# Places and order of loads and evictions around five waits in an eight-core transformer block

## The edit

Five places are edited. (1) VectorE evicts the first value tile earlier in its order, between the pieces of the sixth x tile, and that tile's pieces all come before the second eviction of the fifth turned tile; TensorE turns the fifth tile one step later. (2) The pieces of the sixteenth x tile go to three buffers that are free before it, and only its last piece to the one used by the fourteenth tile; the counts of later users follow, and the rotary tables wait until the sixteenth tile is applied. (3) GpSimd issues the first key weight after 56 applied pieces instead of 62, and the fifth and sixth after 7 and 9 key groups instead of 2 and 4. (4) The second half of the first feed-forward weight block is issued at steps 3, 7, 11 and 15 of unit 32 on, instead of -8, -4, 0 and 4. (5) The norms of chunks 2 and 3 start at steps 50 and 60 instead of 44 and 54.

```diff
--- before.py
+++ after.py
@@ -40,7 +40,7 @@
 
 def ln2_base(c):
 
-    return 24 + 10 * c
+    return 24 + 10 * c + 6 * (c // 2)
 
 
 def ffn_upto(sg):
@@ -244,11 +244,14 @@
 
     def xplace(n):
 
+        if n == HALF - 1:
+            return [xp[0], xp[1], xp[3], xr[3]], [s_xp[0], s_xp[1], s_xp[3], s_x[4][3]], [1, 1, 1, 5]
         if n < HALF:
-            return xst[XSET[n]], s_x[XSET[n]], XSET[:n].count(XSET[n]) + 1
+            return xst[XSET[n]], s_x[XSET[n]], [XSET[:n].count(XSET[n]) + 1] * 4
+        k = (n - HALF) // 2 + 1
         if n % 2 == 0:
-            return xr, s_x[4], XSET.count(4) + (n - HALF) // 2 + 1
-        return xp, s_xp, (n - HALF) // 2 + 1
+            return xr, s_x[4], [k + 4, k + 4, k + 4, k + 5]
+        return xp, s_xp, [k + 1, k + 1, k, k + 1]
 
     def scale_of(n):
 
@@ -362,8 +365,9 @@
                 pe_vrow(t, j, 3)
             for jj in range(j + 1):
                 pe_v1(t, j, jj)
-                if j == 3 and jj >= 1:
-                    pe_turn(t, 4, jj - 1)
+                if j == 3 and jj >= 2:
+                    pe_turn(t, 4, jj - 2)
+        pe_turn(t, 4, 2)
         pe_turn(t, 4, 3)
         for a in range(4, 16):
             t.wait_ge(s_ve, a - 3)
@@ -758,7 +762,7 @@
 
     def dve_piece(v, n, q):
         x, landed, use = xplace(n)
-        v.wait_ge(landed[q], 16 * use)
+        v.wait_ge(landed[q], 16 * use[q])
         for c in (2 * q, 2 * q + 1):
             bs = v.bn_stats(stat[n % 2][:, c * 6:(c + 1) * 6], x[q][:, (c % 2) * 512:(c % 2) * 512 + 512])
         bs.then_inc(s_bs, 1)
@@ -868,13 +872,14 @@
         dve_nm(v, 4)
         dve_piece(v, 5, 0)
         dve_tevict(v, 4, 0)
+        dve_vevict(v, 0)
         dve_piece(v, 5, 1)
         dve_piece(v, 5, 2)
+        dve_piece(v, 5, 3)
         dve_tevict(v, 4, 2)
-        dve_piece(v, 5, 3)
         dve_nm(v, 5)
-        for a in range(3):
-            dve_vevict(v, a)
+        dve_vevict(v, 1)
+        dve_vevict(v, 2)
         dve_piece(v, 6, 0)
         dve_piece(v, 6, 1)
         for j in range(4, 16):
@@ -1092,10 +1097,11 @@
 
     def sp_x(y, n):
         row = 2048 + 128 * n
+        place, landed, _ = xplace(n)
         for q in range(4):
-            if n in XSET_AGAIN:
+            if n in XSET_AGAIN and (n < HALF - 1 or q == 3):
                 y.wait_ge(s_app, 4 * XSET_AGAIN[n] + q + 1)
-            y.dma_start(xst[XSET[n]][q][:], x_full[row:row + 128, 1024 * q:1024 * q + 1024]).then_inc(s_x[XSET[n]][q], 16)
+            y.dma_start(place[q][:], x_full[row:row + 128, 1024 * q:1024 * q + 1024]).then_inc(landed[q], 16)
 
     def sp_xown(y, j, q):
 
@@ -1121,6 +1127,8 @@
             y.wait_ge(s_app, 4 * 2 * HALF)
         elif m >= 2:
             y.wait_ge(s_kt, 4 * (klast(m - 2) + 1))
+        if m == 0:
+            y.wait_ge(s_app, 4 * HALF)
         y.dma_start(tabK[m % 2][:, 0, :], cs_k[:, c0:c0 + 512]).then_inc(s_tk[m % 2], 16)
         y.dma_start(tabK[m % 2][:, 1, :], ss_k[:, c0:c0 + 512]).then_inc(s_tk[m % 2], 16)
 
@@ -1255,7 +1263,7 @@
 
     def wf_step(w, k):
 
-        return 4 * k - 24 if w == 0 else SG0 + 64 * (w - 1) + 1 + 7 * k
+        return (4 * k - 24 if k < 4 else 4 * k - 13) if w == 0 else SG0 + 64 * (w - 1) + 1 + 7 * k
 
     def sp_wkeep(y, w):
 
@@ -1421,16 +1429,16 @@
         for c in range(4):
             g.wait_ge(s_x[XSET[c]][2], 16)
             pool_w(g, c, wv[c])
-        g.wait_ge(s_app, 62)
+        g.wait_ge(s_app, 56)
         pool_w(g, 4, wk[0])
         g.wait_ge(s_app, 64)
         pool_w(g, 5, wk[1])
         g.wait_ge(s_v, 16)
         pool_w(g, 0, wk[2])
         pool_w(g, 1, wk[3])
-        g.wait_ge(s_k, 2)
+        g.wait_ge(s_k, 7)
         pool_w(g, 2, wk[4])
-        g.wait_ge(s_k, 4)
+        g.wait_ge(s_k, 9)
         pool_w(g, 3, wk[5])
         g.wait_ge(s_k, 13)
         pool_w(g, 4, wk[6])
```

## What the kernel has to compute

```python
def layer(x):                       # x: 4 x 4096 x 4096, float32
    x = x + attention(layernorm(x)) # 32 query heads, 8 key/value heads, width 128, rotary positions
    x = x + ffn(layernorm(x))
    return x

def attention(x):
    q, k, v = rope(x @ wq + bq), rope(x @ wk + bk), x @ wv + bv
    k, v = repeat(k, 4), repeat(v, 4)
    return softmax(q @ k.T / sqrt(128)) @ v

def ffn(x):                         # 4096 -> 4096, with a low-rank term chosen by a gate, and a shared one
    return x @ kernel + bias + (x @ A_eff.T) @ B_eff.T + (x @ A_shared.T) @ B_shared.T
```

## Baseline

| | before |
|---|---|
| time of three runs | 4721.34, 5064.25, 5128.62 us |
| the profiled execution: its time / span of its slowest core | 4724.75 / 4723.2 us |
| spans of the eight cores in it | 4708.4 to 4723.2 us |
| granted TensorE clock of the eight cores | 0.995 to 0.997 |
| TensorE matmul busy | 4616.0 us, 98% of the span |
| ScalarE busy | 2602.3 us, 55% |
| VectorE busy | 1280.8 us, 27% |
| GpSimd busy | 177.5 us, 4% |
| chain that ended last | PE 93%, DMA 4%, issue 1%, DVE 1% |

### Its profile

The page is one execution under the profiler, slowest core; times in us unless marked ns, Lnnn a source line. Parts: engine busy times, 40 slices in busy tenths (PEclk is TensorE's granted clock), DMA queues, the critical chain, the costliest instruction groups (busy, mean ns, idle before and its releaser), DMA issues.

```text
span 4723.2 us, 91495 instructions; the slowest of 8 cores (4708.4 to 4723.2 us)
## 1 busy us (share of the span) xinstructions
PE 4616.0 (98%) x34784; PEld 2688.2 (57%) x35328; DVE 1280.8 (27%) x2507; ACT 2602.3 (55%) x2506; POOL 177.5 (4%) x256
## 2 busy tenths in 40 slices
PE   6999999999999999999999999999999999999998
PEld 5444554445555555555566666666666666666644
DVE  5444544313333333333240010140001140000410
ACT  5401530014444444444678888878888878888700
POOL 0000000000000000000000000000000000000011
PEclk9999999999999999999999999999999999999999
DMA  9934663325545555455666776744343543444655
GB/s 235 172 77 116 170 136 86 69 75 126 127 120 131 129 135 122 116 132 123 143 193 144 184 168 143 214 156 118 104 136 106 169 134 107 125 116 117 190 156 128
DMA packets 377745, 643.50 MB, mean 136 GB/s; under 512 B 69675, under 2 KB 251947, under 8 KB 359467
## 3 DMA queue, kind: packets, MB, share of 16 engines
q1 hardware_dynamic: 306093, 498.20, 34.2%
q0 software_dynamic: 36288, 130.04, 18.4%
q10 hardware_dynamic: 34944, 9.39, 1.0%
HBM read 602.76 MB, written 131.22 MB: 155 GB/s over the span
## 4 chain that ended last, share of the span: by engine, by line
PE 93%; DMA 4%; issue 1%; DVE 1%; ACT 0%; SPq 0%; ACTq 0%; DVEq 0%; POOL 0%; POOLq 0%
PE pO L480 19%; PE pF L443 19%; PE pF L541 18%; PE st L465 18%; PE st L351 9%; PE st L344 8%; DMA xt<-x_full 2%; DMA x1c<-out 1%; PE pF L314 1%; PE pF L548 1%; DMA bk_sb<-bkT 1%; DMA WS<-wv 0%; PE pF L512 0%; DVE stat L964 0%; PE pF L498 0%
## 5 line engine op out<-in xcount | busy, mean ns | idle before, releaser
L702 ACT ACTIVATE PT<-st,shift_b 128x1024 bf16<-128x1024 f32 x2048 | 2265.5, 1113 | 883.8 <-PE st L465 858.9
L480 PEld LDWEIGHTS pO<-vb,PT 128*128 128x128 bf16 x16384 | 1092.9, 98 | 463.4 <-issue 6.2
L480 PE MATMUL pO<-vb,PT 128*128 128x129 bf16 x16384 | 1251.4, 220 | 4.6
L465 PE MATMUL st<-qb,kb 128*128 128x512 bf16 x3732 | 1140.5, 379 | 21.8 <-ACT PT L702 2.4
L541 PE MATMUL pF<-Wf,xn2T 128*128 128x512 bf16 x3916 | 1100.3, 379 | 7.5 <-issue 0.5
L443 PE MATMUL pF<-T,Wq 128*128 128x512 bf16 x4096 | 1045.6, 379 | 0.0
L541 PEld LDWEIGHTS pF<-Wf,xn2T 128*128 128x128 bf16 x4096 | 395.0, 98 | 460.9 <-issue 5.8
L443 PEld LDWEIGHTS pF<-T,Wq 128*128 128x128 bf16 x4096 | 380.1, 98 | 362.7
L958 DVE COPY fo<-pF 128x512 f32<-128x512 f32 x128 | 88.4, 691 | 1655.7 <-PE pF L548 1655.7
L351 PE MATMUL st<-T,WS 128*128 128x512 bf16 x2048 | 445.1, 381 | 7.2 <-DVE t2K L796 7.2
L465 PEld LDWEIGHTS st<-qb,kb 128*128 128x128 bf16 x4096 | 343.8, 98 | 170.3 <-issue 5.1
(11 more groups left out here) (77 smaller groups left out, 1591.0 us busy)
## 6 DMA issues: line engine op xcount, KB each, us to landing
Wf<-wfb_d SPq DMA_DIRECT2D x192, 512.0 KB, 5.8
vb<-v_d SPq DMA_DIRECT2D x32, 1040.0 KB, 8.2
Wq<-wq POOLq DMA_DIRECT2D x32, 1024.0 KB, 9.3
tab<-cs_q SPq DMA_DIRECT2D x128, 256.0 KB, 3.9
tab<-ss_q SPq DMA_DIRECT2D x128, 256.0 KB, 4.4
xs<-x_full SPq DMA_DIRECT2D x128, 256.0 KB, 4.2
out<-xs SPq DMA_DIRECT2D x128, 256.0 KB, 3.7
Wf<-wff POOLq DMA_DIRECT2D x64, 512.0 KB, 8.7
```

Of the source, the lines that this page charges most:

```text
L465: mm = t.matmul(st[p % 2][:, c * 512:(c + 1) * 512], keys[:, (2 * p + c) * 128:(2 * p + c + 1) * 128], qb[u % 2][:], start=True, stop=True)
L480: mm = t.matmul(pOt[b][:, 0:129], PT[G % NPT][:, c * 512 + b * 128:c * 512 + b * 128 + 128], vb[kk % 2][:, 2 * p + c, 0:129], start=(p == ...
L702: s.activation(PT[G % NPT][:], st[p % 2][:], AF.Exp, scale=1.0 / math.sqrt(128.0), bias=shift_b[:, 0:1]).then_inc(s_exp, 1)
```

## Forecast, written ahead of the run

TensorE was taken to bound the kernel, busy 4616 us of 4723 us. Terms 1 + 6 - 1 + 5 = 11 us below the undisturbed 4721 to 4725 us gave 4711 us, range 4701 to 4723 us.

## Measured

New time over old: 0.997, so close to no change.

The change makes the kernel faster by 0.3%: the ratio to the kernel before is 0.997, with a 95% interval of 0.9958 to 0.9982. The runs compared took 4710.9 to 4714.35 us, against 4721.34 to 4729.93 us before. In some executions the cores of a die are disturbed; such runs and cores are left out throughout, so that three experiments have a profile of four cores, and four have too few runs for a ratio.

What follows compares the result with a forecast made beforehand.

Steps and rivals of the forecast that it cites:

- The ceiling: Whole kernel: the waits in front of TensorE that the change touches allow about nineteen us, 0.4% of the time.
- the key stage: First rotation of the keys, a 7.2 us wait for the key bias: bias lands some 7 us sooner, 6 us won.
- The price of the early key weight: Last tiles of x: the early weight load runs against them, 1 us lost.
- its way to the slower side: Last two x tiles delayed some 7 us each, bias no sooner: 4733 us; slower by over 2% given chance 0.01.
- First eviction: First value tile: its 4.2 us wait goes, but TensorE's next transposes need a tile normalised no earlier; 1 us won.
- The norm: Last two chunks of the second norm: six later steps of about 1.37 us cover the load wait; 5 us won.
- The later feed-forward weights: First feed-forward block's later weight loads: they remove no wait that the forecast could see; nothing counted.
- the two middle terms: Key stage and last tiles of x: 6 us won on the key bias, 1 us lost to the early key weight.

## Looking back

### Why the prediction was right, and where it was not

The forecast was 4711 us (4701 to 4723 us) and no change beyond 2%; measured were 4710.9 to 4714.35 us. The total held, while two of its terms were too small, in opposite directions, and one of them named the wrong cause. That the total came so close is in part luck.

- **The ceiling.** The forecast took the kernel as bound by TensorE, with at most some 19 us of waits to be won. TensorE is busy for 98% of the span in both kernels, and the slowest core's span fell by 13.7 us, from 4723.2 to 4709.5 us.
- **The main cause is the key stage, and in it the later fifth and sixth key weights.** From the first key multiply to the first attention unit the median core took 883.7 us before and 874.4 us after, 9.3 us less. With these two weights late and nothing else changed, the kernel before took 874.9 us. The forecast gave the stage 6 us, by the argument that one weight is issued earlier and two later, and that the key bias, for which VectorE's first rotary step on the keys waited, lands sooner. Two things in that were wrong. The early weight is hardly needed: put back to its old place in the changed kernel, it leaves 875.4 us. In the kernel before it had landed at 196.7 us on core 4, before the bias was issued at 204.5 us. And the bias was not alone: with it loaded long before, TensorE still waited 4.6 to 14.5 us and the time did not fall (ratio 1.0014), because the store of the last value tile, whose memory the rotary step reuses, took 31.1 us on one core. Both are small transfers issued ahead of the fifth weight. Once that weight stays back, both land in time.
- **The size of the key stage.** The forecast counted the wait alone. On core 4 before, TensorE waited 7.21 us, and the 33 multiplies behind that took 9.89 us, where at the pace of the 128 ahead of it (27.79 us) they take 7.2 us; the granted clock was 0.55 and 0.50 from 230 to 240 us. Wait and slow multiplies are 9.9 us, and the stretch got 10.0 us shorter on this core (884.4 to 874.4 us). In the changed kernel both are gone. TensorE's timeline of core 4 before:

```profile
200.45 27.79 PE L351 MATMUL st<-T,WS 128*128 128x512 bf16 x128
235.45 9.89 PE L351 MATMUL st<-T,WS 128*128 128x512 bf16 x33 [7.21 <-DVE t2K L796]
```

- **The price of the early key weight, the term that was much too small.** The forecast said that it costs the last tiles of x 1 us. It cost a wait of 4.2 to 7.2 us at the sixteenth tile on every core, and on core 4 the eight multiplies behind it took 3.62 instead of 1.89 us at a lower clock. The third piece of that tile took 24.2 us to land on core 4, and 13.4 us with the weight put back to its old place and all else changed. With it put back the wait is gone and the keys begin at 189.8 instead of 198.6 us. Those two profiles are from two chips. On one chip the keys began at 189.8 and 190.4 us in two kernels with the weight late and at 196.9 us in one with it early, all three alike in the rest of this stretch, so that the weight costs some 7 us of the first stretch and wins 1.0 us in the key stage. The forecast had the mechanism as its way to the slower side (some 7 us on each of the last two tiles; it was one tile) and gave it too little weight.
- **First eviction.** The forecast said that the wait of 4.2 us moves to the sixth tile and leaves 1 us. It moved: TensorE waits 3.36 us there on core 4, and the stretch around it got 1.3 to 2.3 us shorter on the median core.
- **The norm.** The forecast was 5 us, by six more steps for chunks whose load was 6 us late on the slowest core. First to last unit got 5.5 us shorter (3354.6 to 3349.1 us). Undoing the later norms alone gives 6.0 us back, 4.9 us of them in the units where the norm acts. This step was right in mechanism and size.
- **The later feed-forward weights.** The forecast said that they remove no wait. That holds for the core that it read. On another, TensorE had waited 3.9 us for keys as unit 32 began. In kernels without this part such a wait of 3.0 to 3.9 us shows on 3 of 20 cores, in kernels with it on none of 32. These show another one instead: on 13 of the 32 cores TensorE waits 0.3 to 2.3 us for queries in unit 33, on none of the 20. That fits the part as the cause of both, but it is not shown: the part was not undone by itself, nor were the new places of the sixteenth tile.

The forecast's 11 us were 1 + 6 - 1 + 5. By the stretches they are 9.3 for the keys and 5.5 for the units, less 3.1 in the first stretch, where the sixteenth tile takes more than the first eviction brings: 11.7 us on the median core. The first stretch is the least sure of them, since it differs by over 10 us between the cores of one run. The errors of the two middle terms, a gain too low by 3 us and a price too low by 3 us or more, cancelled.

On the mechanism of the main cause: in the kernel before, the 16 DMA engines of the slowest core were 97% or more busy in every 5 us from 200 to 235 us, and the bias, issued at 204.5 us, landed after 28.1 us. The Trainium skill, "DMA: Bandwidth & Descriptors", section "Queues, rings and completion order", says that each engine takes turns between the queues that have work, a packet at a time. The trace agrees as far as it goes: a weight issued by GpSimd 10 us behind the small transfers held them up. On all eight cores the bias landed 0.2 to 2.9 us behind that fifth weight, and with it held back, on four cores, 1.1 to 1.2 us behind the fourth. Why a transfer of 4 KB lasts as long as the weights beside it no run here shows.

On the slow multiplies of the sixteenth tile: in the stretches 185 to 190 and 190 to 195 us the granted clock of core 4 in the changed kernel is 0.67 and 0.65, a mix of the two levels of 1.2 and 2.4 GHz, where TensorE had sat idle for 5.30 us. From 195 us it is 1.00. The Trainium skill, "TensorE: Matmul & The Clock Gate", Part 1, says that idleness throttles the array's clock and activity releases it, and this trace agrees. Columns are the stretch, its length, busy us of each engine, granted clock, DMA share and GB/s:

```profile
185.00:190.00 5.00, 2.05 (x11) 1.28 (x12) 2.23 (x5) 4.04 (x6) 0.00 (x0) 0.67 0.12 27
190.00:195.00 5.00, 5.00 (x23) 2.46 (x22) 0.00 (x0) 3.02 (x3) 0.53 (x1) 0.65 0.40 59
195.00:200.00 5.00, 5.00 (x37) 2.76 (x36) 1.98 (x3) 1.02 (x1) 0.00 (x0) 1.00 0.96 116
```

### What to carry to other kernels

When an engine waits for a small transfer, look at what the DMA engines carry until it lands, later issues of other queues included, and hold back the bulk loads that nobody needs yet; moving the small transfer that the profile names may only show the next one. A bulk load that is pulled ahead has a price wherever a transfer with little slack is under way, and it is paid again in clock if TensorE falls idle. When several waits are changed at once, time the stretches between fixed marks on all cores: the total can come out as forecast while its terms do not.

### What the runs showed of the hardware that was not expected

The key bias is 4 KB. In the kernel before it took 28.1 to 31.9 us to land on seven cores, and 15.4 us on the eighth, where it was issued 14.9 us after the first key multiply instead of 2 to 4 us; on every core it landed 0.2 to 2.9 us behind the fifth key weight. With the fifth and sixth weights held back and nothing else changed it took 21.2 to 24.0 us on four cores, behind the fourth weight. So a weight that fills 1 MB, issued 10 to 15 us later on another queue, added some 7 us (29.6 to 22.7 us in the median) to a small transfer that was already issued, and most of the rest passed while the weights ahead of it were landing. In the changed kernel with the first key weight late it took 11.2 us on core 4, where it was issued 11.6 us behind the fourth weight, and 5.8 us on core 2, where it was issued at 215.1 us with the weights nearly in.

A wait of TensorE is paid twice where its clock falls: 7.21 us for the first rotary step were followed by multiplies that took 2.7 us longer, and 5.30 us at the sixteenth tile by at least 1.7 us.
